# A feed-forward phase: weight quantisation over two blocks, earlier input of the next block, a narrow root

### Which function is being tuned?

```python
def ternary_quant(w_fp32, g=64):
    w = w_fp32.astype(bfloat16); w_g = w.reshape(-1, g)
    scale = clip(mean(abs(w_g), -1, keepdims=True), 1e-08, None)
    q = clip(round(w_g / scale), -1, 1)
    w_hat = (q * scale).reshape(w.shape)
    return w + stop_gradient(w_hat - w)
def rms_norm(x):
    return x * rsqrt(mean(x * x, -1, keepdims=True) + eps)
def ffn(x):                       # x: 16 x 128 tokens, 512 wide, after a layer norm
    gate, up = split(x @ ternary_quant(w_gate_up).T)     # w_gate_up: 4096 x 512
    return rms_norm(silu(gate) * up) @ ternary_quant(w_proj).T   # w_proj: 512 x 2048
h = h + ffn(layernorm(h))
```

### Which lines change?

The quantisation of the eight tiles is laid out chunk by chunk over blocks 0 and 1, six tiles starting in block 0 and two in block 1, with its steps in different chunks. POOL has no part in it any more: ACT spreads the scale, and DVE does all the arithmetic; the raw weights have two buffers. The test against the edge becomes a comparison of `|w|` with `scale - |w|`. Block 1's input is normalised, transposed and split in chunks 9 to 14 of block 0; for later blocks the transposes go to the four gate and up banks. The sums of squares come as 128x4 values (one column for each of the four token tiles), the root and reciprocal are taken on these, and a product of ones with `diag` spreads them to 128x512 in `ps_sum`, where DVE reads them. For block 0 this happens in PE's order after chunks 0 and 1 of block 1. The diff, cut to its core:

```diff
-        ms = sb("ms", [P, TW])
-        rms = sb("rms", [P, TW])
+        ms = sb("ms", [P, TB])
+        rms = sb("rms", [P, TB])
+        inv_t = sb("inv_t", [P, TB])
+        diag = sb("diag", [P, TB, T])
         inv = sb("inv", [P, TW])
         hn_f = sb("hn_f", [P, 2, TW])
         hn_hi = sb("hn_hi", [P, JF, TW], F16)
         hn_lo = sb("hn_lo", [P, JF, TW], F16)
         y = wo_raw[:, 2:4]
-        q_raw = sb("qp_raw", [P, 2 * D])
+        q_raw = sb("qp_raw", [P, 2, 2 * D])
         q_abs = sb("qp_abs", [P, 2 * D], BF16)
         q_sign = sb("qp_sign", [P, 2 * D], BF16)
         q_sum = sb("qp_sum", [P, G])
         q_scale = sb("qp_scale", [P, G], BF16)
-        q_edge = sb("qp_edge", [P, G])
-        q_over = sb("qp_over", [P, 2 * D], BF16)
         q_diff = sb("qp_diff", [P, 2 * D], BF16)
-        q_out = sb("qp_out", [P, 2 * D], BF16)
+        q_val = sb("qp_val", [P, 2 * D], BF16)
...
+        QTILES = JF // 2
+        STARTS = (0, 2, 5, 7, 10, 13, JF + 2, JF + 8)
+        EARLY = 6
+        NORM, TURN, SPLIT = 9, 10, 11
+
+        def tile_at(m, j, offset):
+
+            for u in range(QTILES):
+                if STARTS[u] + offset[u >= EARLY] == m * JF + j:
+                    return [u]
+            return []
+
+        def block_at(m, j, first):
+
+            return [j - first] if m == 0 and first <= j < first + TB else []
...
         def transpose_bank(m, t):
 
             if m <= 1 and t in (1, 2):
                 return ps_y[:, t - 1].rearrange("p (k t) -> p k t", t=T)
-            return ps_sum[:].rearrange("p (k t) -> p k t", t=T) if m <= 1 or t == TB - 1 else ps_x[:]
-
-        def chunks(eng, m, step, after=None):
-
-
-            if m == 1:
-                for u in range(2):
+            bank = ps_sum[:] if m <= 1 else [ps_gate[:, 0], ps_gate[:, 1], ps_up[:, 0], ps_up[:, 1]][t]
+            return bank.rearrange("p (k t) -> p k t", t=T)
+
+        def chunks(eng, m, step):
+
+
+            if m < 2:
+                for j in range(JF):
+                    step(j, j % 2)
+            else:
+                with eng.Fori(0, JF // 2) as j2:
                     for b in range(2):
-                        step(u * 2 + b, b)
-                    after(u)
-            with eng.Fori(2 if m == 1 else 0, JF // 2) as j2:
-                for b in range(2):
-                    step(j2 * 2 + b, b)
+                        step(j2 * 2 + b, b)
...
-            sp.dma_start(q_raw[:], w_proj[0:P, 0:2 * D]).then_inc(q_in, 16)
-            with sp.Fori(1, JF // 2) as u:
-                sp.wait_ge(q_sign_done, u)
-                sp.dma_start(q_raw[:], w_proj[bass.ds(u // QF * P, P), bass.ds(u % QF * (2 * D), 2 * D)]).then_inc(q_in, 16)
+            for u in range(QTILES):
+                wait(sp, q_sign_done, u - 1)
+                sp.dma_start(q_raw[:, u % 2], w_proj[u // QF * P:(u // QF + 1) * P, u % QF * (2 * D):(u % QF + 1) * (2 * D)]).then_inc(q_in[u % 2], 16)
...
-                def quantise(u):
-
-                    pool.wait_ge(q_scale_done, u + 1)
-                    wait(pool, q_val_done, u)
-                    nc.gpsimd.tensor_tensor(groups(q_diff), bcast(q_scale), groups(q_abs), ALU.subtract).then_inc(q_diff_done, 1)
-                    pool.wait_ge(q_edge_done, u + 1)
-                    wait(pool, q_out_done, u)
-                    nc.gpsimd.tensor_tensor(groups(q_over), groups(q_abs), bcast(q_edge), ALU.subtract).then_inc(q_over_done, 1)
-
-                if m == 0:
-                    quantise(0)
-                    for b in range(2):
-                        add(2 + b, b)
-                    quantise(1)
-                with pool.Fori(2 if m == 0 else 1, JF // 2) as j2:
+                with pool.Fori(1, JF // 2) as j2:
                     for b in range(2):
                         add(j2 * 2 + b, b)
-                    if m == 0:
-                        quantise(j2)
...
+            def root(m):
+                act.wait_ge(ms_done, m + 1)
+                nc.scalar.activation(rms[:], ms[:], ACT.Sqrt).then_inc(rms_done, 1)
...
+                    if m < 2:
+                        for u_q in tile_at(m, j, (0, 0)):
+                            act.wait_ge(q_in[u_q % 2], 16 * (u_q // 2 + 1))
+                            wait(act, q_keep_done, u_q)
+                            nc.scalar.activation(q_abs[:], q_raw[:, u_q % 2], ACT.Abs).then_inc(q_abs_done, 1)
+                        for u_q in tile_at(m, j, (4, 7)):
+                            store_proj(u_q)
+                        for u_q in tile_at(m, j, (1, 1)):
+                            act.wait_ge(q_scale_done, u_q + 1)
+                            wait(act, q_kept, u_q)
+                            nc.scalar.copy(groups(q_diff), q_scale[:].unsqueeze(2).to_broadcast([P, G, GROUP])).then_inc(q_full_done, 1)
+                        for u_q in tile_at(m, j, (2, 3)):
+                            wait(act, q_out_done, u_q)
+                            nc.scalar.activation(q_sign[:], q_raw[:, u_q % 2], ACT.Sign).then_inc(q_sign_done, 1)
+                        for t in block_at(m, j, SPLIT):
+                            round_x(1, t)
...
-                    first_chunks(act, chunk, quantise)
-                else:
-                    chunks(act, m, chunk, lambda u: store_proj(JF // 2 - 2 + u))
-                if m + 1 < NBLK:
-                    for t in range(TB):
+                chunks(act, m, chunk)
+                for t in range(TB):
+                    if t == 2:
+                        root(m)
+                    if 0 < m < NBLK - 1:
                         round_x(m + 1, t)
-                if m == 0:
-                    store_proj(JF // 2 - 3)
-                act.wait_ge(ms_done, m + 1)
-                nc.scalar.activation(rms[:], ms[:], ACT.Sqrt).then_inc(rms_done, 1)
-                if m == 0:
-                    quantise(JF // 2 - 1)
+            act.wait_ge(inv_mm, NBLK)
+            nc.scalar.copy(inv[:], ps_sum[:]).then_inc(inv_kept, 1)
...
-                nc.vector.tensor_tensor(hn_f[:, b], hid[:, j], inv[:], ALU.mult).then_inc(hn_done, 1)
+                nc.vector.tensor_tensor(hn_f[:, b], inv[:] if m == NBLK - 1 else ps_sum[:], hid[:, j], ALU.mult).then_inc(hn_done, 1)
...
+            def invert(m):
+                dve.wait_ge(sum_mm, m + 1)
+                nc.vector.tensor_scalar(ms[:], ps_sum[:, 0:TB], 1.0 / HF, RMS_EPS, ALU.mult, ALU.add).then_inc(ms_done, 1)
+                dve.wait_ge(rms_done, m + 1)
+                nc.vector.reciprocal(inv_t[:], rms[:]).then_inc(inv_done, 1)
+                dve.wait_ge(inv_done, m + 1)
+                wait(dve, inv_mm, m)
+                nc.vector.tensor_tensor(diag[:], ident[:].unsqueeze(1).to_broadcast([P, TB, T]),
+                                        inv_t[:].unsqueeze(2).to_broadcast([P, TB, T]), ALU.mult).then_inc(diag_done, 1)
+
+            def scale_weights(u):
+                dve.wait_ge(q_abs_done, u + 1)
+                nc.vector.tensor_reduce(q_sum[:], groups(q_abs), AX.X, ALU.add).then_inc(q_sum_done, 1)
+                dve.wait_ge(q_sum_done, u + 1)
+                wait(dve, q_full_done, u)
+                nc.vector.tensor_scalar(q_scale[:], q_sum[:], 1.0 / GROUP, SCALE_MIN, ALU.mult, ALU.max).then_inc(q_scale_done, 1)
+
+            def value_weights(u):
+                dve.wait_ge(q_full_done, u + 1)
+                nc.vector.tensor_tensor(q_diff[:], q_diff[:], q_abs[:], ALU.subtract).then_inc(q_diff_done, 1)
+                dve.wait_ge(q_diff_done, u + 1)
+                wait(dve, q_tr, u)
+                nc.vector.tensor_tensor(q_val[:], q_abs[:], q_diff[:], ALU.add).then_inc(q_val_done, 1)
+
+            def mark_weights(u):
+                nc.vector.tensor_tensor(q_diff[:], q_abs[:], q_diff[:], ALU.is_gt).then_inc(q_keep_done, 1)
+
+            def keep_weights(u):
+                dve.wait_ge(q_val_done, u + 1)
+                dve.wait_ge(q_keep_done, u + 1)
+                nc.vector.tensor_tensor(q_val[:], q_val[:], q_diff[:], ALU.mult).then_inc(q_kept, 1)
+
+            def sign_weights(u):
+                dve.wait_ge(q_kept, u + 1)
+                dve.wait_ge(q_sign_done, u + 1)
+                nc.vector.tensor_tensor(q_val[:], q_val[:], q_sign[:], ALU.mult).then_inc(q_out_done, 1)
...
+                        for u_q in tile_at(m, j, (0, 0)):
+                            scale_weights(u_q)
+                        for u_q in tile_at(m, j, (1, 1)):
+                            value_weights(u_q)
+                        for u_q in tile_at(m, j, (1, 2)):
+                            mark_weights(u_q)
+                        for u_q in tile_at(m, j, (2, 3)):
+                            keep_weights(u_q)
+                        for u_q in tile_at(m, j, (2, 4)):
+                            sign_weights(u_q)
+                        for t in block_at(m, j, NORM):
                             norm(1, t)
-                    first_chunks(dve, chunk, finish_last, norm_ahead)
```

(208 more changed lines are left out.)

### What did one profiled run look like?

The page is one execution under the profiler, slowest core; times in us unless marked ns, Lnnn a source line. Parts: engine busy times, 40 slices in busy tenths (PEclk is TensorE's granted clock), DMA queues, the critical chain, the costliest instruction groups (busy, mean ns, idle before and its releaser), DMA issues. The chain is left out here.

```text
span 798.8 us, 13129 instructions
## 1 busy us (share of the span) xinstructions
PE 724.4 (91%) x4237; PEld 390.5 (49%) x4237; DVE 540.4 (68%) x843; ACT 353.9 (44%) x509; POOL 193.7 (24%) x154
## 2 busy tenths in 40 slices
PE   8999999359999999999869875799999999999997
PEld 4444444246665766666544333344444444444443
DVE  2776779489888888888654777795437542755661
ACT  5665676124242242332433454565226651566320
POOL 2000000461131131121104766244203430244000
PEclk9999999599999999999979997799999999999999
DMA  8677972430000000000000111000010001000011
GB/s 250 210 237 222 271 231 94 153 106 2 1 1 0 0 0 0 0 0 0 1 27 27 53 53 53 1 0 0 14 40 0 0 0 40 14 0 0 1 53 53
DMA packets 25756, 44.07 MB, mean 55 GB/s; under 512 B 5216, under 2 KB 7040, under 8 KB 25728
## 3 DMA queue, kind: packets, MB, share of 16 engines
q1 hardware_dynamic: 24448, 39.52, 15.9%
q0 software_dynamic: 1280, 4.20, 1.8%
HBM read 31.12 MB, written 12.58 MB: 55 GB/s over the span
## 5 line engine op out<-in xcount | busy, mean ns | idle before, releaser
L439 PE MATMUL p_row<-h,act_t 128*128 128x512 f32 x256 | 114.6, 596 | 0.0
L1131 POOL TENSOR_TENSOR wqkv_raw<-wqkv_raw 128x512 f32<-128x512 f32 x56 | 82.4, 1472 | 84.2 <-ACT wqkv_raw L1191 83.3
L1417 PE MATMUL ps_gate<-x_hi,w_gu_t 128*128 128x512 f16 x256 | 99.1, 387 | 3.1 <-ACT wqkv_raw L1186 1.7
L1417 PE MATMUL ps_gate<-x_lo,w_gu_t 128*128 128x512 f16 x256 | 99.0, 387 | 0.0
L1417 PE MATMUL ps_up<-x_hi,w_gu_t 128*128 128x512 f16 x256 | 97.3, 380 | 0.0
L1417 PE MATMUL ps_up<-x_lo,w_gu_t 128*128 128x512 f16 x256 | 97.3, 380 | 0.0
L1279 DVE TENSOR_TENSOR hid<-ps_up,wqkv_raw 128x512 f32 (+1 forms) x64 | 44.2, 691 | 78.2 <-PE ps_up L1417 40.2
L439 PEld LDWEIGHTS p_row<-h,act_t 128*128 128x128 f32 x256 | 46.8, 190 | 51.0 <-issue 51.0
L595 POOL TENSOR_TENSOR r_cos<-qk,rope 128x640 f32<-128x640 f32 x16 | 26.4, 1651 | 171.6 <-DVE qk L723 171.6
L1191 ACT ACTIVATE wqkv_raw<-hid 128x512 f32 (+1 forms) x64 | 40.3, 630 | 60.0 <-DVE hid L1279 58.9
L1177 ACT CAST hn_hi<-hn_f 128x512 f32 (+1 forms) x64 | 39.3, 616 | 29.6 <-DVE hn_f L1244 25.7
(11 more groups left out here) (186 smaller groups left out, 1439.0 us busy)
## 6 DMA issues: line engine op xcount, KB each, us to landing
h<-in_L_ffn_w_gate_up_dram SPq DMA_DIRECT2D x16, 512.0 KB, 6.7
token_table<-h SPq DMA_DIRECT2D x32, 256.0 KB, 3.7
h<-in_L_tok_W_dram SPq DMA_DIRECT2D x7, 1024.0 KB, 8.3
qp_raw<-in_L_ffn_w_proj_dram SPq DMA_DIRECT2D x8, 512.0 KB, 3.7
out_dram<-wo_raw SPq DMA_DIRECT2D x16, 256.0 KB, 2.0
b_bc<-in_L_tok_b_dram SPq DMA_DIRECT2D x8, 256.0 KB, 5.9
h<-in_L_tok_W_dram SPq DMA_DIRECT2D x4, 256.0 KB, 3.9
wqkv_raw<-in_L_attn_Wq_dram SPq DMA_DIRECT2D x1, 1024.0 KB, 6.6
```

What stands on the lines that cost most here:

```text
L439: last = nc.tensor.matmul(p_row[:, j % 2], act_t[:, c % 2, m, j * P:(j + 1) * P], w2[:, c % 2, m], start=(m == 0), stop=(m == KD - 1))
L1131: nc.gpsimd.tensor_tensor(acc, acc, sq[:, b], ALU.add).then_inc(acc_done, 1)
L1417: last = nc.tensor.matmul(bank[:, b], w_gu_t[:, k, bass.ds(col, P)], x[:, m % 2, k], start=(k == 0 and x is x2_hi), stop=(k == KD - 1 and ...
```

### How long did it take before?

| what | value |
|---|---|
| median of 3 runs | 800.57 us (800.3 to 800.96) |
| profiled execution, its own time | 800.59 us |
| its span in the profile | 798.8 us |
| mean granted TensorE clock | 0.965 |
| PE busy | 724.4 us, 91% |
| DVE busy | 540.4 us, 68% |
| ACT busy | 353.9 us, 44% |
| POOL busy | 193.7 us, 24% |
| DMA, mean | 55 GB/s |

### What was expected?

PE was taken as the limit of blocks 0 and 1, needing 124.0 us, 24.0 us less than before. The gain of 24 - 2 - 1 - 0.6 = 20.4 us gave 780.2 us, with a range of 773 to 788 us.

### Faster or slower?

The edit saved 2.4% of the run time.

| kernel | median | runs | lowest to highest |
|---|---|---|---|
| before | 800.43 us | 4 | 799.57 to 800.96 |
| changed | 781.08 us | 4 | 777.75 to 783.38 |

The ratio is 0.9761, with a 95% interval of 0.9743 to 0.9778: faster by 19.35 us. The profiled execution of the changed kernel took 777.75 us (span 775.7 us).

What follows compares the result with a forecast made beforehand.

Steps and rivals of the forecast that it cites:

- PE's own work in the two blocks: Blocks 0 and 1: groups, tile and input transposes, sums and spreading product need PE 124.0 us, 24.0 us less than before.
- Whether DVE keeps up with the tiles: Block 0: six tiles take DVE 28 us of about 60 us, or 52 us with slow bf16 operations; 2 us allowed.
- the two bounds of 4.7 and 8.7 us: DVE's cost per tile: one sum of 1.21 us plus five bf16 operations, at 0.69 us each or at 1.49 us each.
- The way of the root from PE through ACT and back: Start of block 1: DVE starts only when the root has returned after chunk 1; 1 us lost.
- The three later turns: Turns after block 1: no gain since PE is busy; four small products each, under 1 us together, 0.6 us in the sum.
- The way to a slower kernel: All bf16 operations slow, engines waiting in most tiles' steps, gain lost, later turns 1 us each: 803 us; chance of slower 0.04.

### Why was the prediction right, and where its terms were off?

The forecast was 780.2 us, in a range of 773 to 788 us; 781.08 us was measured. The direction, the place and the size of the gain came out. That the number came so close is luck in part, as three terms of the sum were off and nearly cancelled: PE's own work in the two blocks was forecast 5.5 us too high, its waits there 2.9 us too low (2 us allowed for the tiles and 1 us for the root, 5.9 us in the trace), and the later turns 1.7 us too low.

**The main cause** of the 19.35 us is the quantisation of the weights, as forecast: it no longer holds PE up tile by tile. PE's waits within blocks 0 and 1 fell from 21.6 to 5.9 us. With the quantisation left out of both kernels the old one takes 772.9 us and the changed one 770.5 us; so it cost 27.5 us before and costs 10.6 us now, 16.9 us of the 19.3 us. Within it, laying a tile's steps into different chunks is the largest part that the runs show: with all of a tile's steps on ACT and DVE put into one chunk, over the same two blocks and still without POOL, the kernel took 792.6 us, 11.5 us more. PE then waited 5.2 us for the product `hid` and 4.8 us for the normalised input of block 1, which came late as well. Before, PE waited 12.0 us in five pieces for the store of the tile before; now it waits 3.7 us in two pieces for a tile.

**What remains, the turn** from block 0 to block 1 with the narrow root, is worth 2.4 us net, the cost at the later turns included. The late input alone put back gave 783.6 us, the wide root alone put back 783.3 us: by the medians each is worth 2 to 3 us, at the edge of what four runs resolve.

Point by point:

- *PE's own work in the two blocks, 124.0 us.* The two blocks did take 124.4 us in the profiled run, but 118.5 us of it was PE's work and 5.9 us waits. The forecast work was 5.5 us too high: the first group was priced at 3.60 us, read at a clock of 0.50, and took 1.90 us; input transposes were priced at 1.10 us for four, a duration read where the clock was at 0.54 to 0.60; at the full clock they take 0.44 us. Tile transposes were priced at 0.62 us, read right behind a wait; without the wait they take 0.45 us.
- *Whether DVE keeps up with the tiles, 2 us allowed.* Too small: 3.7 us of waits for tiles, and 1.1 us for norm and weight store. A tile costs DVE 6.5 us (1.21 for the sum, 0.57 for the scale, and 0.69, 1.07, 1.36, 0.68 and 0.93 for the five bf16 operations, means of eight), between the two bounds of 4.7 and 8.7 us. Leaving POOL out of the quantisation did not end the meeting with POOL: its addition of the squares falls on the comparison in five of the eight tiles, and that takes 1.76 us instead of 0.69 us.
- *The way of the root from PE through ACT and back, 1 us.* DVE waited 3.0 us for the spreading product at the start of block 1, but PE never waited for that, since it had two banks ahead. PE's one wait at the turn was 1.1 us, and it was for the last split of the input.
- *The three later turns, 0.6 us together.* The four small products take 0.79 us at each, 2.4 us together, and from the first projection to the end the kernel is 2.3 us longer (234.9 against 232.6 us). This term was mis-sized by a factor of four: in the trace each of the four sums, though only one column wide, is two products with a load of 128x128 fp32 weights each, eight loads in 0.97 us. PE was also not quite busy all the time there: it stood for 0.9 us before and 1.1 us after, ahead of the projection behind the last block's chunks.
- *The way to a slower kernel* (every bf16 operation at the longer time, engines waiting for each other in most steps, 803 us) did not come about. The kernel with all of a tile's steps in one chunk shows how far that goes: with the engines waiting for each other it took 792.6 us, 11.5 us more.
- *Not forecast:* the granted clock. In the profiled run of before the first two groups of block 0 took 5.76 us, in the changed one 3.63 us, and before, the turn ran at a granted clock of 0.54 to 0.60. Together with waits of 21.6 us against 5.9 us this makes up the 23.6 us by which the two blocks got shorter in the two traces: 15.7 us of waits, and 7.9 us of PE's own busy time, of which 2.1 us lie in the first two groups and, as an estimate, about 5 us at the turn, where 12.4 us of busy time ran at that clock. Part of this is not the quantisation's doing: with it left out of the old kernel the clock still fell to 0.66 for 5 us at the turn, and the sums and the group behind them took 2.05 and 2.47 us, against 0.86 and 1.73 us at the full clock.

"Spread over two blocks" matters less than it sounds. With all eight tiles in block 0 the kernel took 786.05 us, 5.0 us more; DVE had room for them (52.5 us busy of 61.5 us), and most of the loss was one wait of 5.19 us for the last tile, whose final steps had come to stand behind the root, with a group of 3.04 instead of 1.73 us behind it at a lower granted clock. That a better place for this last tile would save the 5 us was not tried. What POOL's leaving is worth by itself was not tried either: of the 16.9 us, 11.5 us are shown to hang on the layout of the steps, and the other 5.4 us are not divided.

Where two engines met: the Trainium skill, "SBUF — State Buffer", section "Who interferes with whom", says that a DVE instruction with two SBUF inputs contends with a GpSimd instruction that reads SBUF, and that the shared ports are an exclusive lock. The trace agrees: the comparison of 0.69 us took 1.76 us beside an addition on POOL, and ended 0.55 us after it.

### What carries over to other kernels?

When side work on several engines stands inside a pipelined loop, price it by the longest time that one engine is away from the loop's own work: here PE ran on while that stayed under the two chunks that its banks cover, and stopped when a tile kept DVE away for 7.1 us. Put the steps of such a chain into different iterations, so that each hand-off has an iteration to land in: here that was worth 11.5 us, while starting two of the eight tiles in the next block was worth 5.0 us by the medians, and taking work off POOL was not tried by itself. And take durations for a sum from a stretch at the granted clock that is expected of the changed kernel: the group priced at 3.60 us took 1.90 us.

### What did the runs show of the hardware that was not expected?

- The granted clock at the start of the phase was 0.50 (1.2 GHz) from 416 to 420 us in the traces of the kernel before and of its version without quantisation, whose first two groups took 5.76 and 5.79 us. In the six traces of the changed kernel and its variants it was between 0.82 and 1.00 there, and the first group took 1.90 us instead of 3.60 us. The engines' code ahead of this point is the same; the transfers of weights that run there differ. Why the clock differs was not found; it makes 2.1 us of the difference between the traces of before and after.
- The start of the phase moves from run to run: block 0 began at 416.38 us in the profiled run of the changed kernel and between 417.86 and 419.47 us in the five variants of it, and at 418.28 us before. This may be part of the 3.3 us by which that run lies below the median; the other three runs left no trace.
- DVE's scale of 128x16 values, 0.17 us alone, took 0.87 us in three of the eight tiles; one such instruction began at 441.55 us while POOL's addition ran from 441.13 to 442.39 us. So a small operation can be held up as well: that one ended 0.04 us after the addition.
